# Heads of 16 in a Trainium2 decoder: the values product with four 128x32 stationary blocks, each writing 32 partitions, in place of four accumulated 128x128 blocks

## The chip, the cores and the metric

One core of a Trainium2 chip runs one launch of the kernel. The metric is device time in microseconds of that core, the median over the runs shown. The engines are TensorE (PE in the profile; its weight loads are PEld), VectorE (DVE), ScalarE (ACT), GpSimd (POOL) and SyncE (SP), which here only issues DMAs.

## What is computed

A two-layer decoder on x of 32 x 64 tokens with 512 features, all in fp32. Layer 0 is self-attention with 32 query heads and 8 key and value heads of size 16, cross-attention, and a block-sparse feed-forward; layer 1 is self-attention of the same head sizes, cross-attention (16 heads of 96), and a gated feed-forward whose weights are dequantised from 4-bit codes. A residual and a layer norm follow each. The change touches only the two self-attentions, and in them only this line:

```
scores = einsum("bhqd,bhkd->bhqk", rope(q), rope(k)) / sqrt(16) + causal mask
attn   = softmax(scores)
out    = einsum("bhqk,bhkd->bhqd", attn, v)      # the product that is changed
out    = out.transpose(0, 2, 1, 3).reshape(B, S, 512) @ Wo
```

Each batch entry has 64 positions. Two layers x 32 batch entries give 64 such attention units.

## The kernel before, in words

The kernel writes its order out by hand. `Plan` makes one list of steps, and each engine's program walks that list in the same order and waits on semaphores for the others. Tokens are in four groups of 512 (eight batch entries). There are four PSUM rings of two banks each: pp (projections), sc (scores), tr (transposes) and ou (values and output products).

A unit of the heads of 16 is one batch entry, with these steps:

- **AQ** (`quarter`, once for two units): PE projects q (32 MATMULs) and k, v (8 and 8) for 128 tokens. ACT copies swapped halves (L932, L933) and values (L991, L992), DVE multiplies with the cosines (L1207, L1212) and copies the other half of the values (L1216, L1217), POOL adds the sine part (L883, L889).
- **B** (`scores`): PE makes two banks of scores (L1428, four MATMULs of 512 columns) against a block-diagonal K that POOL builds (L851). DVE's `head(0)` and `head(1)` are three operations each: add the causal mask and so free the bank (L1233), row maximum (L1237), subtract it (L1239). ACT takes the exponential (L941), DVE the row sums and reciprocals (L1259, L1262), POOL multiplies (L902). ACT also makes the values' stationary operand here, in `make_vbd` (L925).
- **T** (`turn`): PE transposes the probabilities (L1451, eight MATMULs), ACT copies them to PT (L1017).
- **D** (`output`, one tile of 128 tokens for two units): PE multiplies OT with Wo (L1364, eight MATMULs of 512 columns), DVE adds the result to X (L1279).
- **C** (`values`): PE multiplies V with the transposed probabilities. ACT copies the result from PSUM to OT (L1049).

`heads_of_16` orders them, for unit k, as B(k+1), T(k), then AQ for even k or D for odd k (k of 3 or more), then C(k). With every eighth unit `turn_norms` transposes normed tiles (L1501) before C. In stage 0 the first four odd units are followed by a POS step (rotary tables: DVE L1156 makes one-hot rows, PE multiplies them at L1374, DVE and ACT copy the result). Layer norm runs on DVE as statistics (L1290, L1293) and four normalisations (L1300), once for eight units.

On ACT, `exp_late` places the second exponential of unit k+1 between the two PT copies of unit k. ACT works in order, so C(k), which needs both copies, waits until DVE has finished `head(1)` of unit k+1.

Eight value heads are shared by four query heads each. PT holds the probabilities transposed with two heads on the partitions (64 keys each), as four groups g of 256 columns (4 query heads x 64 queries). `make_vbd` writes the values of heads 2g and 2g+1 into VB as a block-diagonal 128x32 block, for each g. VB is zeroed once at the start. In the kernel before, group g has a 128x128 stationary block, of which only columns 32g to 32g+31 are not zero. The four blocks accumulate into one PSUM result of 128 partitions x 256 columns, in which partitions 32g to 32g+31 belong to group g. The profile puts these MATMULs under L1364, the helper `product`, with the names ou<-PT,VB.

Every fp32 `pe.matmul` shows as two LDWEIGHTS and two MATMUL instructions. So the four of a C step are eight instructions, and the 64 units have 512.

Two other products use less than the whole array. The cross-attention of layer 0 multiplies values with 64 rows (L1468), alternately on partitions 0 to 63 and 64 to 127 and into two banks. The low-rank product of the feed-forward has a stationary block of 16 columns (L1364, pp<-HT,E).

The prediction calls the steps by these letters, with the unit's number in brackets where one is meant.

Of the kernel before, what the change touches and what calls it, by code (L numbers as in the profile page):

```python
# [39 lines left out]
P = 128  # L40
# [428 lines left out]
def decoder_kernel(nc, x_tok, x_T, ctx_T, pos, mask, hd_w, cross0_w, c1T, c2T, w1T, w2t, cross1_w,  # L469
# [8 lines left out]
    with ExitStack() as ctx:  # L478
        def sb(name, shape, dt=F32):
            return ctx.enter_context(nc.sbuf_tensor(name, shape, dt))  # L480
# [16 lines left out]
        VB = sb("VB", [P, 2, 512])  # L497
# [90 lines left out]
        def v_buf(task):  # L588
            return VR[:, task.n % 2, :]
# [82 lines left out]
        def read(eng, ring, *uses):  # L672

            for u in uses:
                if u.act is not None:
                    eng.wait_ge(by_act[ring], u.act)
                if u.dve is not None:
                    eng.wait_ge(by_dve[ring], u.dve)
# [232 lines left out]
        def _(act):  # L911
            def make_vbd(unit):


                r = unit.kbd
                read(act, "pp", unit.quarter.kv)
                if r >= 2:

                    act.wait_ge(full["ou"], hd_units[r - 2].ou[0].n + 1)
                src = v_buf(unit.task).rearrange("p (b g e d) -> p b g e d", b=GB, g=4, e=2)  # L920
                for half in range(2):
                    rows = slice(64 * half, 64 * half + 64)
                    row = VB[rows, r % 2, :]
                    dst = bass.AP(row.tensor, row.offset + 16 * half, [list(row.ap[0]), [2 * 16 + P, 4], [1, 16]])
                    ins = act.activation(dst, src[rows, unit.i, :, half, :], ACT.Copy)  # L925
                ins.then_inc(s_vbd, 1)

# [18 lines left out]
            for st in steps:  # L946
# [12 lines left out]
                if st.kind == "A":  # L959
# [5 lines left out]
                    for what, i, u, r in st.items:  # L965
# [3 lines left out]
                        ps = bank("pp", u)  # L969
# [13 lines left out]
                if st.kind == "AQ":  # L983
# [6 lines left out]
                    ps = bank("pp", st.kv)  # L990
                    act.activation(v2[0:64, 0, :], ps[0:64, P:2 * P], ACT.Copy)  # L991
                    act.activation(v2[64:P, 1, :], ps[64:P, P:2 * P], ACT.Copy).then_inc(by_act["pp"], 1)  # L992
                if st.kind == "B":
                    unit = st.unit
# [7 lines left out]
                if st.kind == "T":  # L1002
                    unit = st.unit
# [5 lines left out]
                    for i, u in enumerate(st.tr):  # L1009
                        act.wait_ge(full["tr"], u.n + 1)  # L1010
                        if unit.task.kind == CROSS1:
                            dst = PT[:, unit.n % 2, i * 512:(i + 1) * 512]
                            src = bank("tr", u)[:, :]
                        else:
                            dst = PT[:, unit.n % 2, :].rearrange("p (b h q) -> p b h q", b=4, h=2)[:, :, i, :]
# [5 lines left out]
                if st.kind == "C":  # L1021
                    unit = st.unit
# [7 lines left out]
                    for i, u in enumerate(st.ou):  # L1030
                        act.wait_ge(full["ou"], u.n + 1)
                        ps = bank("ou", u)
                        if task.kind == HD16:
                            dst = OT[:, :, unit.i * SEQ:(unit.i + 1) * SEQ]
                            src = ps[:, 0:256].rearrange("p (h q) -> p h q", h=4)
                        elif task.kind == CROSS0:
                            m = st.part
                            dst = OT[:, :, 256 * m:256 * m + 256].rearrange(
                                "p h (x e q) -> p e x h q", x=2, e=2)[:, i]
                            src = ps[:, :].rearrange("p (x h q) -> p x h q", x=2, h=4)  # L1040
                        else:
# [5 lines left out]
                            dst = OT[0:96, 0:3, cols].rearrange("p h (b q) -> p b h q", b=2)  # L1047
                            src = src[:, :, 0:3, :]
                        act.activation(dst, src, ACT.Copy).then_inc(by_act["ou"], 1)  # L1049
                if st.kind == "LNT":  # L1050
                    for i, u in enumerate(st.tr):
                        act.wait_ge(full["tr"], u.n + 1)
                        b = st.group * GB + 2 * i
                        if st.stage < 3:
                            dst = HT[:, :, TOK + b * SEQ:TOK + (b + 2) * SEQ]
                            src = bank("tr", u)[:, :].rearrange("p (c n) -> p c n", c=KC)
                        else:
                            dst = paired[:, :, b:b + 2, 1, :]
# [285 lines left out]
        def _(pe):  # L1344
# [17 lines left out]
            def product(ps, pairs):  # L1362
                for i, (lhsT, rhs) in enumerate(pairs):
                    ins = pe.matmul(ps, lhsT, rhs, start=i == 0, stop=i == len(pairs) - 1)  # L1364
                return ins

            pe.wait_ge(s_const, 5 * 16)
            for st in steps:
                if st.kind == "POS":
                    pe.wait_ge(s_ptab, 16)  # L1370
                    ps = take("pp", st.pp[0])
                    for k in range(4):
                        pe.wait_ge(s_oh, 4 * st.group + k + 1)
                        ins = pe.matmul(ps[:, :], ptab[:, k, :], onehot[:, (4 * st.group + k) % 2, :],  # L1374
                                        start=k == 0, stop=k == 3)
                        ins.then_inc(s_ohused if k < 3 else full["pp"], 1)
                if st.kind == "A":
# [9 lines left out]
                    for what, i, u, r in st.items:  # L1387
                        ps = take("pp", u)
                        if what == "q":
                            ins = product(ps[:, :], [(wq[:, c, i * P:(i + 1) * P],  # L1390
                                                           x_cols(task.stage, c, task.group)) for c in range(KC)])
                        elif what == "k":
                            at = task.group * GT if task.kind == CROSS0 else task.group * 2 * GT + i * GT
                            ins = product(ps[0:head, :], [(wk[:, c, :], HT[:, c, at:at + GT]) for c in range(KC)])
                        else:
                            at = task.group * GT if task.kind == CROSS0 else task.group * 2 * GT + i * GT
                            for n in range(4):
                                ins = product(ps[:, n * head:(n + 1) * head],
                                              [(HT[:, c, at + n * P:at + (n + 1) * P], wv[:, c, :]) for c in range(KC)])
                        ins.then_inc(full["pp"], 1)  # L1400
                if st.kind == "AQ":
# [5 lines left out]
                    ps = take("pp", st.q)  # L1407
                    for j in range(4):
                        ins = product(ps[:, j * P:(j + 1) * P],
                                      [(wq[:, c, j * P:(j + 1) * P], HT[:, c, at:at + P]) for c in range(KC)])  # L1410
                    ins.then_inc(full["pp"], 1)
                    ps = take("pp", st.kv)
# [3 lines left out]
                if st.kind == "B":  # L1416
                    unit = st.unit
# [5 lines left out]
                    for i, u in enumerate(st.sc):  # L1423
                        ps = take("sc", u)
                        if task.kind == HD16:
                            pe.wait_ge(s_kbd, unit.kbd + 1)
                            b = unit.i
                            ins = pe.matmul(ps[:, :], QT[:, b, 2 * i:2 * i + 2, :],  # L1428
                                            Kbd[:, unit.kbd % 2, :], start=True, stop=True)
                        elif task.kind == CROSS0:  # L1430
                            for b in range(GB):
                                cols = slice(b * SEQ, (b + 1) * SEQ)
                                ins = pe.matmul(ps[:, cols], QT[:, b, 2 * i:2 * i + 2, :], KT[:, cols],
                                                start=True, stop=True)
                        else:
                            for e in range(2):
                                for h in range(2):
                                    b = 4 * unit.i + 2 * i + e
                                    at = (2 * e + h) * P
                                    ins = pe.matmul(ps[:, at:at + P],  # L1440
                                                    QT[0:96, b, 2 * h:2 * h + 2, :],
                                                    KT1[0:96, b * P:(b + 1) * P], start=True, stop=True)
                        ins.then_inc(full["sc"], 1)
                if st.kind == "T":
                    unit = st.unit
                    for i, u in enumerate(st.tr):
                        n = 2 * unit.n + i
                        ps = take("tr", u)
                        pe.wait_ge(s_prob, n + 1)
                        for b in range(4):  # L1450
                            ins = pe.transpose(ps[:, b * P:(b + 1) * P], E[:, n % 4, b * P:(b + 1) * P], ident[:, :])  # L1451
                        ins.then_inc(full["tr"], 1)
                if st.kind == "C":
                    unit = st.unit
                    task = unit.task
                    pe.wait_ge(by_act["tr"], unit.t.tr[1].act)
                    read(pe, "pp", *task.proj["v"])
                    v = v_buf(task)
                    pt = PT[:, unit.n % 2, :]
                    if task.kind == CROSS0:  # L1460


                        ps = [take("ou", u) for u in st.ou]
                        for x in range(2):
                            for e in range(2):
                                i = 2 * st.part + x
                                rows = slice(64 * e, 64 * e + 64)
                                ins = pe.matmul(ps[e][:, x * 256:(x + 1) * 256], v[rows, i * P:(i + 1) * P],  # L1468
                                                pt[rows, i * 256:(i + 1) * 256], start=True, stop=True)
                                if x:  # L1470
                                    ins.then_inc(full["ou"], 1)
                        continue
                    for i, u in enumerate(st.ou):
                        ps = take("ou", u)
                        if task.kind == HD16:
                            pe.wait_ge(s_vbd, unit.kbd + 1)
                            ins = product(ps[:, 0:256], [(VB[:, unit.kbd % 2, g * P:(g + 1) * P],
                                                          pt[:, g * 256:(g + 1) * 256]) for g in range(4)])
                        else:
                            for e in range(2):  # L1480
                                b = 4 * unit.i + 2 * i + e
                                at = (2 * i + e) * 256
                                ins = pe.matmul(ps[0:96, e * 256:(e + 1) * 256], v[:, b * 96:(b + 1) * 96],
                                                pt[:, at:at + 256], start=True, stop=True)
                        ins.then_inc(full["ou"], 1)
                if st.kind == "D":
# [5 lines left out]
                    for i, u in zip(st.tiles, st.ou):  # L1492
                        ps = take("ou", u)
                        product(ps[:, :], [(OT[:, j, i * P:(i + 1) * P], wo[:, j, :])
                                           for j in range(3 if task.kind == CROSS1 else 4)]).then_inc(full["ou"], 1)
                if st.kind == "LNT":
                    for i, u in enumerate(st.tr):
                        ps = take("tr", u)
                        pe.wait_ge(s_xn, TILES * st.n + i + 1)
                        for c in range(KC):  # L1500
                            ins = pe.transpose(ps[:, c * P:(c + 1) * P],  # L1501
                                               X[:, st.group * TILES + i, c * P:(c + 1) * P], ident[:, :])
                        ins.then_inc(full["tr"], 1)
                if st.kind == "Z":
# [3 lines left out]
                    ps = take("pp", st.pp[0])  # L1508
                    product(ps[0:RANK, :], [(c1_sb[:, c, :], x_cols(2, c, st.group))
                                            for c in range(KC)]).then_inc(full["pp"], 1)  # L1510
                if st.kind == "F1":
# [14 lines left out]
                    for i2, u in enumerate(st.sc):  # L1526
                        ps = take("sc", u)
                        for e in range(2):
                            at = task.group * GT + (2 * i2 + e) * P
                            ins = pe.matmul(ps[:, e * ROW:(e + 1) * ROW], zT[:, at:at + P],  # L1530
                                            c2_sb[:, sub * ROW:(sub + 1) * ROW], start=True, stop=True)
                        ins.then_inc(full["sc"], 1)
                    first_products(1)
                if st.kind == "F2":
                    task = st.task
                    pe.wait_ge(by_dve["sc"], task.f1.sc[1].dve)
                    for c, u in enumerate(st.tr):
                        ps = take("tr", u)[:, 0:256].bitcast(BF16)
                        for i in range(TILES):
                            ins = pe.transpose(ps[:, i * P:(i + 1) * P], chosen[:, task.n % 2, i, c * P:(c + 1) * P],  # L1540
                                               ident_b)
                        ins.then_inc(full["tr"], 1)
                if st.kind == "F3":
                    task = st.task
                    for c, u in enumerate(st.sc):
                        ps = take("sc", u)
                        pe.wait_ge(by_act["tr"], task.f2.tr[c].act)
                        pe.matmul(ps[:, :], ties, chosenT[:, c, :], start=True, stop=True).then_inc(full["sc"], 1)
                if st.kind == "F4":
# [3 lines left out]
                    for i, u in enumerate(st.ou):  # L1553
                        ps = take("ou", u)
                        product(ps[:, :], [(hsel[:, c, i * P:(i + 1) * P], w2[:, c, :])
                                           for c in range(2)]).then_inc(full["ou"], 1)
                if st.kind == "G1":
# [6 lines left out]
                    for c in range(2):  # L1564
                        for ring, u, w in (("pp", st.gate[c], mats[0]), ("sc", st.up[c], mats[1])):
                            ps = take(ring, u)
                            product(ps[:, :], [(w[:, k, c * P:(c + 1) * P], x_cols(5, k, task.group))
                                               for k in range(KC)]).then_inc(full[ring], 1)
                if st.kind == "G2":
# [4 lines left out]
                    for i, u in enumerate(st.ou):  # L1574
                        ps = take("ou", u)
# [97 lines left out]
```

## Time and profile before

| what | value |
|---|---|
| median of 3 runs | 3896.3 us |
| lowest, highest | 3895.36, 3899.04 us |
| span of the profiled execution | 3896.6 us |
| TensorE clock granted in it, mean share of full speed | 0.990 |
| PE busy | 3756.3 us, 96% |
| PE weight loads busy | 2118.2 us, 54% |
| DVE busy | 2031.0 us, 52% |
| ACT, POOL busy | 951.7 us, 938.7 us (24% each) |

The profiled execution is listed with its span alone; that span lies inside the range of the three runs. Busy time of PE is the union of its MATMUL instructions; they are pipelined and their ends are modelled, so the distance between starts tells more than a duration. Units of the heads of 16 run from 30 to 382 us (stage 0) and from 2220 to 2580 us (stage 3).

### The profile page before, as it was taken

To read this page: it belongs to the slowest core of one execution; us is meant where nothing else is said; L and a number is where in the kernel's file an instruction comes from. 1 tells how busy PE (TensorE), PEld (TensorE's weight loads), DVE (VectorE), ACT (ScalarE), POOL (GpSimd) and SP (SyncE) were. 2 spreads that over 40 slices of the span, in tenths; PEclk is the share of its full clock that TensorE was granted. 3 is DMA by queue.
4 is the path that set the end of the run, shared out by engine and by line. 5 is a ranking of instruction groups with operands and counts; after the bars stand their busy time and mean duration, and the time that the engine had idled before them with its cause. 6 is when DMAs were issued, how large, how long until landed. Compare 5 with 4: busy or idle time off the path is not lost. (4 is left out here: it accounts for less than half of the span.)

```text
span 3896.6 us, 38628 instructions
## 1 busy us (share of the span) xinstructions
PE 3756.3 (96%) x14392; PEld 2118.2 (54%) x14392; DVE 2031.0 (52%) x3331; ACT 951.7 (24%) x1946; POOL 938.7 (24%) x844
## 2 busy tenths in 40 slices
PE   7998999999999999999999889999999999999998
PEld 5665555555555555544444566666566655444443
DVE  6875332232232222333444668745544356999995
ACT  3443322222222222211101144423222222000000
POOL 4444433333333333300000245411011110000000
PEclk9999999999999999999999999999999999999999
DMA  4000000000000000100000100010100000111101
GB/s 172 28 1 11 28 1 28 28 1 27 1 28 27 1 27 1 28 19 11 11 22 11 48 1 12 1 48 1 32 11 26 6 2 10 33 37 39 33 27 43
DMA packets 83542, 89.63 MB, mean 23 GB/s; under 512 B 28304, under 2 KB 59408, under 8 KB 82720
## 3 DMA queue, kind: packets, MB, share of 16 engines
q1 hardware_dynamic: 83360, 87.16, 7.3%
q8 instruction: 119, 1.95, 0.2%
q14 instruction: 63, 0.52, 0.0%
HBM read 82.96 MB, written 4.19 MB: 22 GB/s over the span
## 5 line engine op out<-in xcount | busy, mean ns | idle before, releaser
L1364 PE MATMUL pp<-HT,W 128*128 128x512 f32 (+2 forms) x3904 | 1331.3, 494 | 29.7 <-DMA HT<-x_T 13.9
L1364 PEld LDWEIGHTS pp<-HT,W 128*128 128x128 f32 (+1 forms) x3904 | 633.7, 191 | 626.3 <-issue 608.7
L1364 PE MATMUL ou<-W,OT 128*128 128x512 f32 x1920 | 852.0, 595 | 10.4 <-DVE X L1279 9.7
L1364 PEld LDWEIGHTS ou<-W,OT 128*128 128x128 f32 x1920 | 355.1, 190 | 436.6 <-issue 399.9
L902 POOL TENSOR_TENSOR E<-E,small 128x512 f32<-128x512 f32 x256 | 264.4, 1054 | 1146.9 <-DVE small L1262 1146.9
L1279 DVE TENSOR_TENSOR X<-X,ou 128x512 f32<-128x512 f32 x448 | 303.4, 681 | 432.7 <-PE ou L1364 432.1
L874 POOL TENSOR_TENSOR SW<-SW,AUX 128x512 f32<-128x512 f32 x160 | 203.4, 1271 | 556.1 <-ACT SW L933 556.0
L1190 DVE TENSOR_TENSOR QT<-pp,AUX 128x512 f32<-128x512 f32 x128 | 88.5, 692 | 429.8 <-ACT SW L933 429.8
L941 ACT ACTIVATE E<-E 128x512 f32<-128x512 f32 x256 | 161.3, 630 | 593.3 <-DVE E L1252 351.9
L932 ACT ACTIVATE SW<-pp 64x512 f32<-64x512 f32 x224 | 122.6, 548 | 727.6 <-PE pp L1364 726.5
L1364 PEld LDWEIGHTS pp<-W,HT 128*128 128x128 f32 x2304 | 267.4, 192 | 17.0 <-issue 15.8
L1364 PE MATMUL pp<-W,HT 128*128 128x128 f32 (+1 forms) x2304 | 269.8, 275 | 0.0
L1137 DVE SCALAR_TENSOR_TENSOR W<-VB,W 128x1024 f32<-128x1024 bf16 x168 | 205.9, 1225 | 5.8
L1364 PE MATMUL ou<-W,PT 128*128 128x512 f32 x448 | 198.7, 596 | 2.7 <-DVE X L1279 1.6
L1364 PE MATMUL ou<-PT,VB 128*128 128x256 f32 x512 | 139.4, 421 | 43.0 <-ACT PT L1017 43.0
L1259 DVE TENSOR_REDUCE small<-E 128x8 f32<-128x512 f32 (+1 forms) x256 | 169.0, 660 | 0.0
L906 POOL TENSOR_SCALAR small<-small 128x4 f32<-128x4 f32 x24 | 5.5, 230 | 671.9 <-DVE small L1293 671.9
L1082 ACT ACTIVATE PT<-pp 128x512 f32<-128x512 f32 x56 | 33.4, 597 | 538.7 <-PE pp L1364 538.7
L878 POOL TENSOR_TENSOR QT<-QT,SW 128x512 f32<-128x512 f32 x128 | 161.9, 1265 | 11.5 <-DVE QT L1190 1.5
L1137 DVE SCALAR_TENSOR_TENSOR AUX<-VB,AUX 128x1024 f32<-128x1024 bf16 x126 | 154.4, 1225 | 4.3
L1049 ACT ACTIVATE OT<-ou 128x512 f32<-128x512 f32 (+2 forms) x256 | 125.1, 515 | 128.0 <-PE ou L1364 108.3
L1017 ACT ACTIVATE PT<-tr 128x512 f32<-128x512 f32 x256 | 142.8, 587 | 48.2 <-PE tr L1451 47.2
(103 smaller groups left out, 3878.1 us busy)
## 6 DMA issues: line engine op xcount, KB each, us to landing
W<-cross_q SPq DMA_DIRECT2D x8, 1024.0 KB, 5.6
W<-cross_o SPq DMA_DIRECT2D x8, 1024.0 KB, 8.6
HT<-x_T SPq DMA_DIRECT2D x4, 1024.0 KB, 11.7
X<-x_tok SPq DMA_DIRECT2D x4, 1024.0 KB, 15.8
HT<-ctx_T SPq DMA_DIRECT2D x4, 1024.0 KB, 16.0
HT<-ctx_T SPq DMA_DIRECT2D x16, 256.0 KB, 4.8
out<-X SPq DMA_DIRECT2D x4, 1024.0 KB, 4.3
W<-w1T SPq DMA_DIRECT2D x7, 512.0 KB, 4.0
```

Of the source, the lines that this page charges most:

```text
L874: pool.tensor_tensor(sw3, sw3, sinv, ALU.mult).then_inc(s_swsin, 1)
L878: pool.tensor_tensor(dst, dst, sw3, ALU.add).then_inc(s_rope, 1)
L902: pool.tensor_tensor(e3, e3, rinv[:, n % 4, 0:blocks].unsqueeze(2).to_broadcast([P, blocks, 512 // blocks]), ALU.mult).then_inc(s_prob, 1)
L932: act.activation(SW[0:64, r % 2, 0:n], bank("pp", u)[64:P, 0:n], ACT.Copy)
L941: act.activation(E[:, n % 4, :], E[:, n % 4, :], ACT.Exp, scale=SCALE[unit.task.kind]).then_inc(s_exp, 1)
L1017: act.activation(dst, src, ACT.Copy).then_inc(by_act["tr"], 1)
L1049: act.activation(dst, src, ACT.Copy).then_inc(by_act["ou"], 1)
L1137: link(dve.scalar_tensor_tensor(out=acc, in0=dq_e, scalar=float(CODE[code]), in1=acc, op0=ALU.mult, op1=ALU.add))
L1190: dve.tensor_tensor(dst, blocked(ps[:, :], GB), cosv, ALU.mult).then_inc(by_dve["pp"], 1)
L1259: dve.tensor_reduce(sums[:, n % 4, 0:blocks], blocked(E[:, n % 4, :], blocks), AX.X, ALU.add).then_inc(s_sum, 1)
L1279: dve.tensor_tensor(X[:, tile, :], X[:, tile, :], bank("ou", u)[:, :], ALU.add).then_inc(by_dve["ou"], 1)
L1364: ins = pe.matmul(ps, lhsT, rhs, start=i == 0, stop=i == len(pairs) - 1)
```

## The change

Per group g, the stationary block becomes the 32 columns that are not zero, and its product goes straight to partitions 32g to 32g+31, with no accumulation over groups. `make_vbd` writes its blocks 32 columns apart instead of 160. VB keeps its size; columns 128 and up are now unused by the heads of 16.

```
@@ make_vbd
-                    dst = bass.AP(row.tensor, row.offset + 16 * half, [list(row.ap[0]), [2 * 16 + P, 4], [1, 16]])
+                    dst = bass.AP(row.tensor, row.offset + 16 * half, [list(row.ap[0]), [2 * 16, 4], [1, 16]])
@@ tensor engine, step C
-                            ins = product(ps[:, 0:256], [(VB[:, unit.kbd % 2, g * P:(g + 1) * P],
-                                                          pt[:, g * 256:(g + 1) * 256]) for g in range(4)])
+                            for g in range(4):
+                                ins = pe.matmul(ps[32 * g:32 * g + 32, 0:256],
+                                                VB[:, unit.kbd % 2, 32 * g:32 * g + 32],
+                                                pt[:, g * 256:(g + 1) * 256], start=True, stop=True)
```

## Rows read from the trace of the kernel before

**Rows 1.** The page: busy time by engine, clock and PE in 40 slices

```profile
PE 3756.3 (96%) x14392; PEld 2118.2 (54%) x14392; DVE 2031.0 (52%) x3331; ACT 951.7 (24%) x1946; POOL 938.7 (24%) x844
PE   7998999999999999999999889999999999999998
```

**Rows 2.** Instructions of tile VB: ns min/median/max, first and last start

```profile
L1364 PEld LDWEIGHTS ou<-PT,VB x512: 186/190/338, 46.0 to 2578.9; 128*128 128x128 f32 x171
L1364 PE MATMUL ou<-PT,VB x512: 379/379/796, 46.1 to 2579.1; 128*128 128x256 f32 x171
```

**Rows 3.** Timeline of PE, two units: start, length from first start to last end

```profile
293.21 1.89 PE L1364 MATMUL ou<-PT,VB 128*128 128x256 f32 x8
294.94 1.88 PE L1428 MATMUL sc<-KR,QT 128*128 128x512 f32 x4
...
301.79 1.99 PE L1364 MATMUL ou<-PT,VB 128*128 128x256 f32 x8 [0.66 <-ACT PT L1017]
303.62 1.88 PE L1428 MATMUL sc<-KR,QT 128*128 128x512 f32 x4
305.34 1.04 PE L1451 MATMUL tr<-ident,E 128*128 128x128 f32 x8
...
311.57 0.60 PE L1364 MATMUL ou<-PT,VB 128*128 128x256 f32 x2
```

**Rows 4.** Timeline of PE around a product of 64 rows (cross-attention 0)

```profile
421.93 0.59 PE L1364 MATMUL pp<-HT,W 128*128 128x512 f32 x1
...
422.45 1.14 PE L1468 MATMUL ou<-PT,VR 64*128 64x256 f32 x8
...
423.20 0.38 PE L1468 MATMUL ou<-PT,VR 64*128 64x256 f32 x2
423.51 0.70 PE L1364 MATMUL pp<-HT,W 128*128 128x512 f32 x1
```

**Rows 5.** Timeline of PE and PEld, product with 16 stationary columns

```profile
1739.68 3.59 PE L1364 MATMUL pp<-HT,E 128*16 128x512 f32 x8 [0.89 <-ACT HT L1060]
...
1740.11 0.09 PEld L1364 LDWEIGHTS pp<-HT,E 128*16 128x16 f32 x1 [0.34 <-issue]
```

**Rows 6.** Timeline of DVE and ACT before C(25), units 24 to 26

```profile
295.18 0.28 DVE L1217 COPY VR<-pp 64x128 f32<-64x128 f32 x1
...
296.00 0.69 DVE L1233 TENSOR_TENSOR E<-sc,causal 128x512 f32<-128x512 f32 x1 [0.54 <-PE sc L1428]
...
301.16 0.58 ACT L1017 ACTIVATE PT<-tr 128x512 f32<-128x512 f32 x1
```

**Rows 7.** Timeline of DVE after C(21), and of POOL before T(26)

```profile
265.38 0.69 DVE L1233 TENSOR_TENSOR E<-sc,causal 128x512 f32<-128x512 f32 x1 [1.87 <-PE sc L1428]
...
301.51 2.05 POOL L902 TENSOR_TENSOR E<-E,small 128x512 f32<-128x512 f32 x2 [3.51 <-DVE small L1262]
```

**Rows 8.** Timeline of DVE and PE through a layer norm

```profile
302.85 2.47 DVE L1290 BATCH_NORM_STATS2 small<-X 128x6 f32<-128x512 f32 x4
...
311.21 3.75 DVE L1300 TENSOR_SCALAR X<-X,small 128x512 f32<-128x512 f32 x4
...
316.59 0.69 DVE L1233 TENSOR_TENSOR E<-sc,causal 128x512 f32<-128x512 f32 x1
...
321.99 3.47 PE L1364 MATMUL ou<-PT,VB 128*128 128x256 f32 x8 [2.49 <-ACT PT L1017]
```

**Rows 9.** Timeline around a POS step

```profile
79.06 2.91 DVE L1156 TENSOR_SCALAR W<-W 128x512 f32<-128x512 f32 x3
...
80.35 3.93 PE L1374 MATMUL pp<-W 128*128 128x512 f32 x8 [0.20 <-DVE W L1156]
```

**Rows 10.** Windows: us, busy by engine, clock granted to TensorE

```profile
244.13:321.99 77.86, 72.82 (x401) 53.76 (x401) 61.22 (x125) 35.27 (x84) 40.46 (x43) 1.00 0.00 1
321.99:345.00 23.01, 19.05 (x60) 12.29 (x61) 13.19 (x25) 6.78 (x17) 7.85 (x8) 0.86 0.00 1
```

## The prediction

> **What bounds the kernel now.** I read the page first. PE is busy for 96% of the span, and nothing else reaches 53% [rows 1]: time taken from PE should reach the end unless the stage where it is taken waits for something else. The changed instructions come next: 512 MATMULs in 64 C steps, each modelled at 379 ns, with weight loads of 190 ns [rows 2]. The distance of starts is what counts. C(24) begins at 293.21 and the next product at 294.94, so C takes 1.73 us, 0.216 us for each of eight instructions. C(25) begins at 301.79 after a wait and takes until 303.62, 1.83 us [rows 3]: after a wait the first weight load is exposed, which costs 0.10. All C steps together are about 64 x 1.78 = 114 us, and that is the most the change can touch.
>
> Then the timeline around them. In half the units C waits for ACT's copy PT, 0.66 us at C(25) [rows 3]. That copy ends at 301.74 and hangs on a chain that starts with DVE's head for the next unit at 296.00 [rows 6]. So this stretch alternates between PE and the DVE-ACT chain, and a shorter C only helps where the chain moves with it.
>
> **One C step.** Removed are eight passes of 128 stationary columns. Added are eight passes of 32 columns, still 256 moving columns each, so one pass costs the same 0.216 us. The gain can only come from passes of different blocks running at once, on four column strips. Rows 4 show such overlap for row strips. Eight MATMULs of 64 rows and 256 columns start at 422.45, and the next product at 423.51, which is 1.06 us where the same number takes 1.73 with whole blocks. Two start together at 423.20, and 423.51 - 422.45 is 0.10 + 4 x 0.216 + 0.10. So both fp32 passes of one block run beside those of the other.
>
> The price of changing the shape is there too. The MATMUL before starts at 421.93 and streams until 422.36 (512 columns, twice 0.2135), so 0.09 us pass empty, and the first weights cost 0.10. On the way out 0.09 pass again (423.41 to 423.51), and the next MATMUL is modelled at 0.70 in place of 0.59, another 0.10 [rows 4]. Together that is 0.39 us a step. A C step after a wait already pays for its first weights and its emptying is hidden by the wait, so it pays 0.20.
>
> With four strips the eight passes need two slots, 0.43 us. A C after a wait becomes 0.10 + 0.43 + 0.20 = 0.73, plus 0.02 for staggered starts: 0.75 against 1.83, a gain of 1.08. Without a wait it is 0.75 + 0.10 against 1.73, a gain of 0.88. The short weight loads themselves give nothing: 16 columns load in 0.09 us instead of 0.19, yet the eight passes over 512 columns still take 3.59 us [rows 5], as loads hide under the pass before.
>
> No row shows column strips overlapping. The bounds are two slots (above), and eight, one after the other, by rows 5, where the same strip is used eight times. I take two, since rows 4 are the nearest case: several blocks ready, each in a part of the array of its own, separate places in PSUM. The Trainium skill, "TensorE: Matmul & The Clock Gate", section "Measured speedup vs the span model", gives 2.38x for three column tiles of 32 over 512 columns. If a fourth scaled alike (3.2x), the passes would take about 0.55 us instead of 0.43, and my estimate from that page would be some 5 us less gain in all. No run here shows that.
>
> ACT's writes into VB (L925) keep their shape and only change their stride. They cost nothing, and neither do the other queues: no DMA moves.
>
> **What passes to the end.** Four cases, counted over the timeline of the 64 steps.
>
> A C after a wait (like C(21) or C(25) where no norm follows) is followed by B, T and AQ on PE. DVE had been idle 1.87 us before the next head [rows 7], more than 1.08. POOL's probabilities end at 303.56 and T(26) starts at 305.34 [rows 3, 7], a slack of 1.78, of which 0.70 stays. All 1.08 pass. There are 22 of these: 23.8 us.
>
> A C without a wait, where DVE has over 0.88 us idle behind it: 9 of these, 7.9 us.
>
> A C without a wait as C(24). DVE's last copy of AQ ends at 295.46 and its next head starts at 296.00, 0.54 later [rows 6]. Those copies depend on AQ, not on C. So B comes 0.88 earlier, but the head only 0.54, and the rest shows up as a longer wait before C(25), 0.66 growing to about 1.0. There are 11 of these, and five at the start with 0.48: 8.3 us.
>
> The remaining 17 give nothing. Through a layer norm DVE is the bound. From its head at 296.00 it works without a pause through statistics (302.85), normalisations (311.21) and the head at 316.59, and C(27) at 321.99 follows that head by 5.40 [rows 6, 8]. C(25) and C(26) lie in it, and so does a pair in every eight units. In POS steps PE waits for DVE's one-hot rows [rows 9].
>
> The sum is 23.8 + 7.9 + 8.3 = 40.0 us. For one group of eight (244.13 to 321.99 [rows 10]) it is 3 x 1.08 + 0.88 + 2 x 0.54 = 5.2 us of 77.86.
>
> Clock: eight C steps now run partly at half clock, C(27) takes 3.3 us [rows 8], and the stretch behind it is granted 0.86 [rows 10]. A two-slot C at half clock saves about 1 us more than I counted, 8 us at most. Against that, PE will idle longer before the C behind each norm (2.49 us now [rows 8], about 4 then), and it is behind such a wait that C(27) ran at half clock. Five more falls that cost PE 1.7 us each would be 8 us. I set both to nothing and keep 8 each way for the range.
>
> 3896.6 - 40.0 = 3856.6 in the profiled span. That span is 0.3 above the median of the runs, so I say 3856.
>
> **Rivals.** *Partial overlap.* The two fp32 passes of a block stay in order and the next block's first pass can only run beside the second pass of the one before: five slots. Then a C gains 0.43 after a wait and 0.23 without: 22 x 0.43 + 25 x 0.23 = 15 us, 3881. Against it stands that rows 4 need four slots for eight, not six. Four moving streams at once might still not be fed at full rate, with a time between 3856 and 3881.
>
> *No overlap, slower.* All four blocks need the same 128 rows of the array, and rows 4 only show blocks on different rows side by side. If blocks with common rows queue, C keeps its eight slots and pays the change of shape. That is 22 x 0.20 + 25 x 0.39 = 14 us, 3910. It turns at the point where overlap saves less than the 0.2 to 0.4 us of switching, which is between seven and eight slots. If, besides, each block's weights could only be loaded once the block before was through, as each exposed load costs 0.10, C would grow by another 0.7: 47 x 0.7 = 33 us, 3943. The Trainium skill, "TensorE: Matmul & The Clock Gate", section "The mechanism", says this rule: a load overlaps running MATMULs only where the row group differs. By that rule, rows 5 should show exposed loads between eight passes on the same rows, and they do not (3.59 us is eight passes back to back), so I give it little.
>
> *The shape is not used.* If the block is still run on the whole array, nothing changes: 3896. Against it, rows 5 load 16 columns in half the time of 128.
>
> **How the numbers follow.** Two-slot overlap has 0.68, partial overlap 0.12, no overlap 0.11, no overlap with exposed loads 0.03, whole array 0.06. A measurement of this kernel can tell about 0.2%, 7.8 us. The first case is faster by over that in all its range and partial overlap nearly always, so faster is 0.79, same 0.07, slower 0.14. The forecast's own range is 40 us of gain with 8 either way for the clock, up to 17 more if the 17 others pass too, and 5 to 10 less for slower feeding: 3836 to 3870. Partial overlap reaches 3884. The range is 3836 to 3884.
>
> **What would show it.** In the changed profile, tile VB has 512 MATMULs of 128x32 with weight loads near 0.1 us, and a C step lasts about 0.34 + 0.38 = 0.72 us from first start to last end, with the next product 0.65 behind its first start. Waits before odd C steps grow to 1.0 us or more. The group that took 77.86 takes about 72.7. DVE's idle time before L1233 in odd units falls by about 1. If the starts in C are 0.216 apart one by one, there is no overlap and the forecast is wrong. If C is short but the groups keep 77.9, then my reading of what bounds them is wrong.

## The result, and the profile after

The changed kernel takes 3859.1 us (median of four runs, 3857.2 to 3862.9) against 3896.6 before: 0.9907 of it, 95% interval 0.9893 to 0.9921, or 37.4 us less. A second set of four runs on another occasion gave 3861.0 and 0.9911 (0.9896 to 0.9926). The forecast was 3856, a gain of 40. The profiled execution has a span of 3855.4, which is 41.2 below that of before.

The page of the changed kernel, the same lines as [rows 1]:

```profile
PE 3691.8 (96%) x14365; PEld 2028.6 (53%) x14392; DVE 2028.7 (53%) x3331; ACT 951.4 (25%) x1946; POOL 942.0 (24%) x844
PE   7898999999999999999999988899999999999998
```

PE's busy time fell by 64.5 us, and the span by 41.2. So more of PE's time is idle than before. Tile VB, as in [rows 2], with what PE waited for before it:

```profile
L1478 PEld LDWEIGHTS ou<-PT,VB x512: 106/109/156, 46.2 to 2537.3; 128*32 128x32 f32 x171
L1478 PE MATMUL ou<-PT,VB x512: 379/403/637, 46.2 to 2537.5; 128*32 128x256 f32 x171
its engine sat idle before it (us, times) until:
  ACT PT L1017: 147.8, 77
```

The blocks are 32 wide, there are still 512 passes, and a load takes 0.109 us in place of 0.190. The timeline of PE through units 24 to 27, as in [rows 3]:

```profile
284.60 0.64 PE L1478 MATMUL ou<-PT,VB 128*32 128x256 f32 x8
285.17 1.98 PE L1428 MATMUL sc<-KR,QT 128*128 128x512 f32 x4
286.99 1.04 PE L1451 MATMUL tr<-ident,E 128*128 128x128 f32 x8
287.86 3.60 PE L1364 MATMUL ou<-W,OT 128*128 128x512 f32 x8
292.17 0.64 PE L1478 MATMUL ou<-PT,VB 128*32 128x256 f32 x8 [0.71 <-ACT PT L1017]
292.74 1.98 PE L1428 MATMUL sc<-KR,QT 128*128 128x512 f32 x4
...
301.74 0.64 PE L1478 MATMUL ou<-PT,VB 128*32 128x256 f32 x8 [0.78 <-ACT PT L1017]
...
312.36 1.08 PE L1478 MATMUL ou<-PT,VB 128*32 128x256 f32 x8 [3.76 <-ACT PT L1017]
```

Read the distances. Eight passes begin at 292.17, and the scores follow at 292.74, so a C step holds PE for 0.57 us where it took 1.83 [rows 3]. The scores after it are modelled at 1.98 in place of 1.88: their first weights are exposed. So C costs 0.67, and the gain is 1.16 after a wait. Eight passes of 0.216 one by one would be 1.73. They take 0.57 with the emptying behind them, and that is two slots (0.43), the 0.09 of emptying [rows 4] and 0.05 more. So they do overlap four at a time.

Then the waits. The one before C(27) was 2.49 [rows 8] and is now 3.76, and C(27) itself runs at half clock (1.08 long in place of 0.64), as it did before. C(19), eight units earlier, is new in that. Before the change, and after it:

```profile
244.13 1.99 PE L1364 MATMUL ou<-PT,VB 128*128 128x256 f32 x8 [2.49 <-ACT PT L1017]
```

```profile
237.78 1.08 PE L1478 MATMUL ou<-PT,VB 128*32 128x256 f32 x8 [3.76 <-ACT PT L1017]
238.79 3.78 PE L1428 MATMUL sc<-KR,QT 128*128 128x512 f32 x4
```

It ran at full clock before, and now it and the scores behind it run at half. The window of the eight steps, as in [rows 10]:

```profile
237.78:312.36 74.58, 67.02 (x401) 44.15 (x401) 60.77 (x125) 35.27 (x84) 41.05 (x43) 0.96 0.00 1
```

It runs from C(19) to C(27) as before. It takes 74.58 us in place of 77.86, which is 3.3 less, and the clock granted in it fell from 1.00 to 0.96. DVE is busy for 61 us in both.

### The profile page after: what moved, and what is told of

It reads as the page before. It is cut to its first block and busy times, and to the rows that moved or that the text cites. A ratio compares the mean times of both kernels' runs of the same rounds, so it can differ in the third digit from the quotient of the medians.

```text
span 3855.4 us, 38601 instructions
## 1 busy us (share of the span) xinstructions
PE 3691.8 (96%) x14365; PEld 2028.6 (53%) x14392; DVE 2028.7 (53%) x3331; ACT 951.4 (25%) x1946; POOL 942.0 (24%) x844
## 5 line engine op out<-in xcount | busy, mean ns | idle before, releaser
L1451 PEld LDWEIGHTS tr<-ident,E 128*128 128x128 f32 x1024 | 122.3, 144 | 60.9 <-issue 57.4
L1428 PE MATMUL sc<-KR,QT 128*128 128x512 f32 x256 | 142.8, 685 | 3.4 <-POOL KR L851 2.5
```

The costliest lines, as they stand in the source:

```text
L1428: ins = pe.matmul(ps[:, :], QT[:, b, 2 * i:2 * i + 2, :], Kbd[:, unit.kbd % 2, :], start=True, stop=True)
```

## The experiments

Each was timed beside the kernel before the change, on the same chip. The ratio is to that kernel.

**Is it the overlap?** `two_strips` keeps the eight passes and gives them two strips of 64 columns.

```
-                            for g in range(4):
-                                ins = pe.matmul(ps[32 * g:32 * g + 32, 0:256],
-                                                VB[:, unit.kbd % 2, 32 * g:32 * g + 32], ..., start=True, stop=True)
+                            for g in range(4):
+                                m = 64 * (g // 2)
+                                ins = pe.matmul(ps[m:m + 64, 0:256],
+                                                VB[:, unit.kbd % 2, 64 * g:64 * g + 64], ...,
+                                                start=g % 2 == 0, stop=g % 2 == 1)
@@ make_vbd: block g at column 64 * g + 32 * (g % 2)
```

> The changed kernel with 64-column blocks: groups 0 and 1 accumulate into partitions 0 to 63, groups 2 and 3 into 64 to 127; still eight passes of 256 columns a C step. Strips (my theory: slots = passes / strips, 0.216 us each): four slots, so the product after C starts about 1.00 us behind C's first start where it is 0.57 with four strips, and each C that counts costs 0.43 more: 47 x 0.43 = 20 us, 3879 us (3868 to 3886). Rival, less work (the gain comes from dropping the accumulation and from short weight loads, not from overlap): accumulation is back in half, loads are longer, passes run one by one, near 3890 to 3905.

Measured: 3865.5 us, 0.9923 (0.9910 to 0.9937). Its timeline of PE, C(16) and C(17):

```profile
209.25 1.09 PE L1480 MATMUL ou<-PT,VB 128*64 128x256 f32 x8
210.28 1.98 PE L1429 MATMUL sc<-KR,QT 128*128 128x512 f32 x4
...
216.84 1.09 PE L1480 MATMUL ou<-PT,VB 128*64 128x256 f32 x8 [0.27 <-ACT PT L1018]
217.86 1.99 PE L1429 MATMUL sc<-KR,QT 128*128 128x512 f32 x4
```

The next product starts 1.02 us behind C's first start, as "slots = passes / strips" gives: two slots more than 0.57, 0.45 us. "Less work" is out. Yet the kernel is only about 6 us slower than with four strips, not 20. The expectation charged all 47 C steps that count, and forgot the cap of 0.54 us that the prediction itself put on 16 of them: two strips already reach it. C(16) to C(17) takes 7.59 us here (209.25 to 216.84), and the like pair with four strips 7.57 (284.60 to 292.17). With 31 steps at 0.45 it is 14 us. I put the rest down to the clock, which was not tried by itself: in the window 30 to 385 us this kernel is granted 0.96, the changed one 0.94. The runs fit that. The profiled execution is the slowest of the five, with a clock of 0.989 and a span of 3869.7, and that is 14 us above the changed kernel's 3855.4; the other four have 0.991 over the whole span, against 0.986 or 0.987 in the changed kernel, and take 3864 to 3866.

`one_strip` lets all four blocks write partitions 0 to 31.

```
-                                ins = pe.matmul(ps[32 * g:32 * g + 32, 0:256],
+                                m = 32 * g if unit.kbd < 8 else 0
+                                ins = pe.matmul(ps[m:m + 32, 0:256],
```

> The changed kernel, but from the ninth unit of each stage on all four 128x32 blocks write partitions 0 to 31, so that they share one strip; the products of groups 0 to 2 are overwritten and partitions 32 to 127 are left stale. Same instructions and loads as the changed kernel. Strips: eight slots one after the other plus the price of changing the shape (0.20 after a wait, 0.39 without): slower than the kernel before, 3905 us (3898 to 3914). Less work: as fast as the changed kernel, 3859.

The unit counter in fact runs over both stages, so only the first eight units of stage 0 kept their four strips. Measured: 3897.3 us, 1.0007 (0.9998 to 1.0016). C(21) in it:

```profile
262.69 1.91 PE L1479 MATMUL ou<-PT,VB 128*32 128x256 f32 x8 [0.36 <-ACT PT L1017]
264.53 1.98 PE L1428 MATMUL sc<-KR,QT 128*128 128x512 f32 x4
```

With the same instructions, the same short loads and no accumulation, the whole gain is gone: what made C short is that the blocks lie in different strips. Eight slots: 1.84 us to the next product, plus its 0.10 of exposed weights, 1.94 against 1.83 before. The price of the shape is thus 0.11 after a wait where I had 0.20, because the first 32-column load exposes about 0.02 us and not 0.10. The kernel is at par with before and not 10 us above it. The price is smaller, eight units keep four strips, and C(24) to C(25) is even shorter than before, 8.50 us (294.05 to 302.55) against 8.58: DVE's subtract there takes 0.79 and not 1.09. The part on the capped case, below, says why.

**What holds PE before C?** `exp_after` moves ACT's two exponentials of unit k+1 behind both PT copies of unit k. `exp_after_b` does the same to the kernel before.

```
@@ ACT, step B
-                    exponential(unit, 0)
                     if unit.exp_late:
                         late = unit
                     else:
+                        exponential(unit, 0)
                         exponential(unit, 1)
@@ ACT, step T
                         act.activation(dst, src, ACT.Copy).then_inc(by_act["tr"], 1)
-                        if late:
-                            exponential(late, 1)
-                            late = None
+                    if late:
+                        exponential(late, 0)
+                        exponential(late, 1)
+                        late = None
```

> The changed kernel; ACT makes both exponentials of unit k+1 after both PT copies of unit k, so C(k) no longer waits for DVE's head of unit k+1. Chain (my theory: PE's waits before C are that ordering alone): the waits of about 1.3 us in odd units and 3.9 us behind a norm go, some come back before T, where POOL's end was only 0.6 us ahead: 3830 us (3812 to 3845). Rival, DVE throughput (DVE has no more to give in these stages): the wait only moves to T, 3852 to 3862.

> The same reordering on ACT, on the kernel before the change (four accumulated 128x128 blocks). Chain: it gains too, 3880 us (3868 to 3892), and the distance to the kernel exp_after is larger than 37 us (45 to 60), since a shorter C then also passes in the norm stretches. DVE throughput: about 3896, and the distance stays 37 or less.

Measured: `exp_after` 3823.8 us, 0.9818 (0.9805 to 0.9831); `exp_after_b` 3855.5 us, 0.9899 (0.9886 to 0.9913). The first is the fastest kernel of the study, 1.8% below the one before, with the arithmetic of the changed one. The window C(19) to C(27) of each, `exp_after_b` first:

```profile
235.04:309.40 74.36, 72.39 (x401) 54.06 (x400) 61.71 (x125) 36.14 (x85) 40.51 (x43) 1.00 0.00 1
```

```profile
229.82:299.58 69.76, 64.70 (x401) 42.98 (x400) 60.98 (x125) 36.17 (x84) 41.50 (x43) 1.00 0.00 1
```

Most of the waits were that ordering. PE's waits for PT in front of C, first in the changed kernel and then in `exp_after`:

```profile
PE ou L1478 <- ACT PT L1017: 60.8, 37, 7.1
```

```profile
PE ou L1479 <- ACT PT L1017: 14.7, 11, 2.4
```

More came back than I forecast (35 us by the ratios, where I had 29, and 39, where I had 16). Not all of the 35 is the chain: the clock is at 1.00 in both windows, where the changed kernel has 0.96, and the group takes 69.76 us against 74.58. The next experiment brings that group to 71.60 with nothing but work for PE. The other half of the expectation is wrong: the distance between the two is 31.8 us, not 45 to 60. In `exp_after` other waits come up. From the same list:

```profile
PE tr L1452 <- POOL E L902: 17.4, 21, 2.4
PE tr L1504 <- ACT HT L1061: 16.7, 21, 2.7
...
PE pp L1375 <- DVE W L1157: 11.0, 4, 4.0
PE sc L1429 <- POOL KR L851: 10.3, 8, 2.5
```

With C short and most of its own wait gone, the chain through DVE and POOL closes on PE in other places, and a C step passes on 4.6 us in a group of eight (74.36 - 69.76) where it is 8 x about 1.06 shorter.

**Where is the rest of the gain?** PE now idles longer in front of the C behind each norm: counted from the end of the columns streamed before, 3.9 us in the changed kernel and 2.7 before the change (3.76 and 2.49 as the profile counts it). `fill4` gives it work there, in six units.

```
+FILL = 4
@@ PE, step C
+                    if task.kind == HD16 and unit.kbd % 8 == 3 and unit.kbd % 32 > 3:
+                        idle = take("ou", st.ou[0])
+                        for _ in range(FILL):
+                            pe.matmul(idle[:, :], ident[:, :], wslot(task.wset)[:, 0:512], start=True, stop=True)
                     pe.wait_ge(by_act["tr"], unit.t.tr[1].act)
```

The changed kernel was timed again beside it.

> The changed kernel once more, beside the kernels below: 3859 us (3855 to 3862).

> The changed kernel; in the six units whose C waits 3.9 us behind a layer norm, PE runs four products of 128x512 (3.4 us, of the identity with weights, into the bank that C then overwrites) while it would wait. Clock (my theory: the part of the forecast gain that is missing went to more time at half clock behind these waits): half-clock time in the two stages falls from 82 us to about 55, and the kernel is 4 to 10 us faster, 3852. Rival (the missing part is DVE-bound anyway): the clock may rise, the time stays within 2 us of 3859.

Measured: the changed kernel 3861.0 us (0.9911), `fill4` 3846.2 us, 0.9873 (0.9858 to 0.9888): 14.9 us faster, with 24 products more. Its window C(19) to C(27), and the filled wait:

```profile
236.23:307.83 71.60, 67.84 (x408) 44.62 (x408) 60.41 (x125) 35.28 (x84) 41.55 (x43) 1.00 0.00 1
```

```profile
303.90 3.60 PE L1460 MATMUL ou<-W,ident 128*128 128x512 f32 x8
307.83 0.64 PE L1483 MATMUL ou<-PT,VB 128*32 128x256 f32 x8 [0.33 <-ACT PT L1018]
```

At full clock the group takes 71.60, 6.3 us less than before the change. The four groups that run from norm to norm take 71.60, 71.60, 71.57 and 71.57, where the changed kernel has 73.65, 74.58, 73.88 and 73.64. The rival (the missing part is DVE-bound anyway) is out, and the gain is larger than I thought. The clock granted in the 7 us from the start of each of the six C shows it directly. Before the change it is 0.76, 1.00, 0.78, 1.00, 1.00 and 0.76, so it falls behind three of them. In the changed kernel it is 0.76, 0.61, 0.58, 0.78, 0.76 and 0.59, and in `fill4` it is 1.00 five times and then 0.97.

`fill_all` adds one such product in the other odd units, of which the first are the POS steps.

```
-                    if task.kind == HD16 and unit.kbd % 8 == 3 and unit.kbd % 32 > 3:
+                    if task.kind == HD16 and unit.kbd % 2 and unit.kbd % 32 > 3:
-                        for _ in range(FILL):
+                        for _ in range(FILL if unit.kbd % 8 == 3 else 1):
```

> As fill4, and one such product (0.85 us) in the other odd units, which wait 0.4 to 1.3 us. Clock: little beyond fill4, since no fall follows these waits, 3852; where the wait is 0.43 us the product delays C by 0.4, up to 3 us back.

Measured: 3851.7 us, 0.9888 (0.9871 to 0.9904). It is 5.6 us slower than `fill4`: a group takes 72.20, so a filling longer than the wait costs its overhang and wins nothing.

The control is `fill3_b`: three products in the same waits of the kernel before. The edit is that of `fill4` with FILL = 3.

> The kernel before the change, with three products (2.56 us) in the six waits of 2.7 us before C behind a layer norm. Clock: before the change only three of these six waits are followed by a fall (one in four groups of eight), so there is little to win back: 0 to 6 us faster, 3892, against 15 us on the changed kernel. Rival (filling helps in some other way, the same in both kernels): about 15 us faster, 3881.

Measured: 3891.0 us, 0.9988 (0.9979 to 0.9997), 4.3 us faster than before. The granted clock behind all six C is then 1.00. So filling as such is worth little, and it is worth 15 us where the change had made the waits longer. Of these 15, about 4 were there to be won before the change, and about 11 are its doing.

**Do the norm stretches belong to DVE?** `norm_half` leaves out half the columns of each normalisation in stages 0 and 3.

```
-                        dve.tensor_scalar(X[:, tile, :], X[:, tile, :], ...
+                        w = DIM // 2 if st.stage in (0, 3) else DIM
+                        dve.tensor_scalar(X[:, tile, 0:w], X[:, tile, 0:w], ...
```

> The changed kernel; the four normalisations of a layer norm in stages 0 and 3 cover 256 of 512 columns, and the other half of X stays unnormalised. DVE-bound (my theory for the 12 norm-stretch C steps that were forecast to give nothing): each of six norm stretches gets shorter by the DVE time taken out, about 1.5 us, and the waits before C fall from 3.9 to about 2.4: 9 to 12 us faster, 3849. Rival (PE or the clock set these stretches): within 3 us of 3859.

Measured: 3851.3 us, 0.9888 (0.9873 to 0.9902), 9.7 us faster than the changed kernel. The number is the expected one, but not for the expected reason. The same normalisations in the changed kernel and in this one:

```profile
301.59 3.75 DVE L1300 TENSOR_SCALAR X<-X,small 128x512 f32<-128x512 f32 x4
```

```profile
300.30 3.22 DVE L1301 TENSOR_SCALAR X<-X,small 128x256 f32<-128x256 f32 x4
```

Half the columns took only 0.53 us off. C(25) to C(27) went from 20.19 us (292.17 to 312.36) to 19.66 (290.87 to 310.53), so what DVE lost the stretch lost too, one to one. That is what "DVE sets this stretch" means. Six such stretches are 3 us. The other 6 to 7 I put down to the clock (0.96 granted from 30 to 385 us, against 0.94); that was not tried by itself. Since the run changes both, it confirms where the bound is, not the size.

## Why the prediction was right, and which of its terms were off

*One C step: overlap over column strips, two slots.* Right. Four strips give 0.57 us to the next product, two give 1.02, one 1.84. This is the step that no row of before showed. The rule of the Trainium skill, "TensorE: Matmul & The Clock Gate", section "The mechanism", by which a load overlaps running MATMULs only where the row group differs, does not hold here as it stands. All four blocks share the 128 rows, and their eight passes fit into 0.57 us together with eight loads, which at 0.109 us each would alone be 0.87. Even with one strip the loads are hidden: it takes 1.84 us, where eight passes of 0.216 are 1.73. The same section names a second way past running MATMULs, a load into a background weight buffer; no row here tells whether it is that.

*The size of a C step.* Too small by 0.08. The term was 1.08 after a wait and 0.88 without; the rows give 1.16 and 0.96. I charged the first 32-column load with the 0.10 us of a wide one. The median pass of 403 ns, against 379, shows 24 ns. The 0.43 us for two slots was right, and neither slower feeding nor the 0.55 us of the prediction's other estimate came about.

*The capped case, 0.54.* Right in some of these steps and too small in others. From C(24) to C(25) it was 8.58 us and is 7.57 (284.60 to 292.17), 1.01 less. 0.10 of that is only moved: C(24) now starts 0.99 us behind the product before it (283.61 to 284.60), where it was 0.89, so the step is worth 0.91. DVE's head came 0.51 earlier behind its last copy (0.31 in place of 0.82 from start to start), which is the term. In the changed kernel:

```profile
286.47 0.28 DVE L1217 COPY VR<-pp 64x128 f32<-64x128 f32 x1
286.78 0.69 DVE L1233 TENSOR_TENSOR E<-sc,causal 128x512 f32<-128x512 f32 x1
```

What I missed lies in its subtract. Before:

```profile
296.96 1.04 POOL L851 TENSOR_TENSOR KR<-KR,small 128x512 f32<-128x512 f32 x1
...
297.45 1.09 DVE L1239 TENSOR_TENSOR E<-E,small 128x512 f32<-128x512 f32 x1
```

And in the changed kernel:

```profile
288.23 0.69 DVE L1239 TENSOR_TENSOR E<-E,small 128x512 f32<-128x512 f32 x1
...
288.25 1.57 POOL L851 TENSOR_TENSOR KR<-KR,small 128x512 f32<-128x512 f32 x1
```

Before, POOL started first and DVE took 1.09; after, DVE starts 0.02 us ahead and takes 0.69, and now POOL is the one that takes longer, 1.57. The head moved by 0.51, and so won that race for 0.40 more. C(16), C(40), C(48) and C(56) are the same case. But the race is not always won. From C(20) to C(21), behind a C and scores at half clock, the changed kernel takes 7.96 us (249.10 to 257.07):

```profile
252.22 1.05 POOL L851 TENSOR_TENSOR KR<-KR,small 128x512 f32<-128x512 f32 x1
...
252.74 1.08 DVE L1239 TENSOR_TENSOR E<-E,small 128x512 f32<-128x512 f32 x1
```

POOL is first again, and the step gives 0.62 from C to C and not 1.01; less the 0.10 that is only moved, that is the forecast term. C(12), C(34) and C(52) are like it. In C(44) the two start together, DVE takes 1.58, and the step gives 0.11. In `fill4`, where no C behind a norm runs at half clock, C(12), C(20), C(44) and C(52) take 7.57 or 7.58. So part of what a fall costs comes in this way. It also shows in the waits: the one before C(21) grew to 1.10, as forecast, and the one before C(25) only to 0.71.

*What gives nothing.* Right for the norm stretches: C(25) to C(27) took 20.20 us (301.79 to 321.99 [rows 3, 8]) and takes 20.19, with two C steps in it that are more than 1 us shorter. POS steps gave nothing either: C(3) to C(9) went from 66.3 to 67.8 us, as falls of the clock came there too (granted 1.00 before, 0.95 now, and also 0.95 in `fill4`, which fills nothing there).

*The sum.* With the sizes measured at full clock, 22 x 1.16 + 9 x 0.96 + 11 x 0.91 + 2.4 is 46.6 us in place of 40.0. For the group of eight it is 3 x 1.16 + 0.96 + 2 x 0.91 = 6.26, and `fill4` takes 71.60 there where it was 77.86, 6.26 less. `fill4` as a whole is 49.6 us below the kernel before, about 4 of which that kernel could have had too.

*The clock.* This is the step that failed. I set it to nothing and kept 8 us each way. It cost the changed kernel about 11 us net: 14.9 is what `fill4` wins back, all it adds is work for PE, and 4.3 of that can be won before the change as well. The shorter C at half clock gave little against that. I had named the cause, a longer wait before the C behind each norm, but allowed it 8 us, as five more falls at 1.7. The four groups from norm to norm are 2.0 to 3.0 us longer than in `fill4`. From 30 to 385 us the clock granted is 0.97 before, 0.94 in the changed kernel, and 0.97 again in `fill4`. Some 7 us too little in the sizes and some 9 to 11 too much in the clock (46.6 less the 37.4 measured is 9) nearly cancel. So 3856 against 3859 is closer than the working deserves, and that closeness is luck.

*The rivals.* Partial overlap (3881), no overlap (3910), exposed loads (3943) and the unused shape (3896) are out by the 0.57 us of a C step and by the first experiments. No overlap, made on purpose, came to 3897 and not 3910.

Left open: how the falls are spread outside the norms. The profiled execution had 41 us less span and the medians 37 less, so they differ from run to run, and I did not take stage 0's POS steps apart.

## What to carry to other kernels

Where a stationary block is mostly zeros, give each dense part its own strip of the array and of PSUM: eight passes took the time of two, for 0.1 to 0.2 us of switching. Before you count such a gain, find what ends last in each stretch, and look at what PE does with the time it wins. If it waits longer, its clock may take the gain back, as about 10 of 47 us here, and the order of a neighbour's queue (two exponentials ahead of a copy) can be worth as much as the change itself (35 us beside 37, the recovered clock included).

## What the runs showed of the hardware

- Column strips overlap in fp32, although all blocks use the same rows: 0.57, 1.02 and 1.84 us to the next product for eight passes over four, two and one strip. With four and with two strips both fp32 passes of a block found their place beside those of the others.
- More work took less time. 24 products of no use, 0.85 us each, in waits of PE made the kernel 14.9 us faster, while the granted clock from C(19) to C(27) rose from 0.96 to 1.00.
- A DVE subtract and a POOL multiply of 128x512 that meet do not run side by side: the one that started first keeps its time, the other takes 0.1 to 0.5 us longer. Before, POOL ends at 298.00 and DVE at 298.54; in `one_strip` POOL ends at 298.75 and DVE at 299.29, 0.54 behind POOL both times. The Trainium skill, "SBUF — State Buffer", section "SBUF: two separate sides", says that a VectorE instruction with two SBUF inputs and a GpSimd one that reads SBUF take a shared pair of ports as an exclusive lock for the whole instruction, and that the loser waits. These rows agree within 0.15 us, as a whole subtract takes 0.69 and this one ends 0.54 behind POOL. Where they start together, in C(44), DVE is the one that waits (1.58). Four DVE normalisations took 3.75 us at 512 columns and still 3.22 at 256, with POOL at work beside them; that POOL held those too was not tried.
